# Cross-attention and routed experts: the weighted sum of values in two halves between score tiles, and two shifted pairs between the projections

### What does this kernel compute?

```python
x = x + _L0_xattn_ref(_layernorm(x), ctx_1024, ctx_1024, mask, ...)      # "layer 0" of the attention rounds
x = x + _L0_ffn_ref(_layernorm(x), gate_w, w1, w2)                       # 8 experts, 64 top tokens per batch and expert, gelu
x = x + _L1_xattn_ref(_layernorm(x), ctx_1024, ctx_1024, ..., decay)     # "layer 1"
x = x + _L1_ffn_ref(_layernorm(x), ...)                                  # self-attention ("layer 2"), then 8 experts, top 2, relu

scores = einsum('bhqd,bhkd->bhqk', q, k) / sqrt(hd)                      # masked, or decay added
attn = softmax(scores, axis=-1)
ctx = einsum('bhqk,bhkd->bhqd', attn, v)
return ctx @ Wo + bo
```

### Which lines change?

On TensorE, `shifted` for pairs 0 and 1 goes between the two projections. `weigh` is called once for each key tile, and each of the sixteen gaps between score tiles gets one item: in even steps one `shifted`, in odd steps one half of `weigh`. On ScalarE, the exponentials of pairs 0 and 1 stand between the read-outs of the two projections, the first split of queries and keys (`high_parts`) follows the second read-out, and the second (`middle_parts`) follows the exponential of pair 3 and no longer that of pair 2. On VectorE each transposition of weighted values (`turn_group`) comes one score tile later. No instruction's size changes, and none is added or dropped.

```diff
--- before.py
+++ after.py
@@ -835,6 +835,13 @@
                     act.wait_ge(g_split, 2 * q.n + 1)
                     nc.scalar.copy(QKP[1], QKFLAT).then_inc(a_split, 1)
 
+                def exponential(pr):
+
+                    act.wait_ge(p_st, 8 * t.n + pr + 1)
+                    wait(act, p_pv, QUADS * t.n + pr // 2 - 1)
+                    nc.scalar.activation(PT[pr % 4].rearrange("p h a t -> p (h a t)"),
+                                         PTT[pr % 2][:, :, :].rearrange("p h k -> p (h k)"), ACT.Exp).then_inc(a_exp, 1)
+
                 if la is not None:
                     r = la % 2
                     if isinstance(q.n, int) and q.n % NB == 0:
@@ -854,24 +861,22 @@
                     wait(act, g_split, 2 * q.n)
                     for i, w in enumerate(projections(la)):
                         if i == 1:
+                            if lc is not None:
+                                exponential(0)
+                                exponential(1)
                             act.wait_ge(p_a, 4 * q.n + 3)
                         bias = BQ4[r] if w == 0 else BQK[r][:, 1]
                         for c in range(CT):
                             ins = nc.scalar.activation(QK32[:, w, c, :], PS[1 - i][:, c * T:(c + 1) * T], ACT.Identity,
                                                        bias=bias[:, c:c + 1], scale=0.25 if w == 0 else 1.0)
                         ins.then_inc(a_bank, 1)
+                    high_parts()
                     if lc is None:
-                        high_parts()
                         middle_parts()
                 if lc is not None:
-                    for pr in range(NH // 2):
-                        act.wait_ge(p_st, 8 * t.n + pr + 1)
-                        wait(act, p_pv, QUADS * t.n + pr // 2 - 1)
-                        nc.scalar.activation(PT[pr % 4].rearrange("p h a t -> p (h a t)"),
-                                             PTT[pr % 2][:, :, :].rearrange("p h k -> p (h k)"), ACT.Exp).then_inc(a_exp, 1)
-                        if pr == 0 and la is not None:
-                            high_parts()
-                        if pr == 2 and la is not None:
+                    for pr in range(0 if la is None else 2, NH // 2):
+                        exponential(pr)
+                        if pr == 3 and la is not None:
                             middle_parts()
                         if lr is not None and pr == (3 if lr == 0 else 4):
                             router_input(routed(lr, t.n - 1), lr)
@@ -1195,16 +1200,15 @@
                 score(0, 0)
                 score(0, 1)
                 score(1, 0)
+                score(1, 1)
                 if lc is not None:
                     turn_group(0)
-                score(1, 1)
                 score(2, 0)
                 score(2, 1)
                 score(3, 0)
+                score(3, 1)
                 if lc is not None:
                     turn_group(1)
-                score(3, 1)
-                if lc is not None:
                     h = Steps(dve, v_ot, HEAD_STEPS * t.n + 2)
                     invert(h)
                 score(4, 0)
@@ -1214,9 +1218,9 @@
                 if lc is not None:
                     turn_back(h, t, 0)
                 score(5, 0)
+                score(5, 1)
                 if lc is not None:
                     turn_group(2)
-                score(5, 1)
                 score(6, 0)
                 if lp == 2:
                     dve.wait_ge(p_a, 4 * (z.n - 1) + 1)
@@ -1225,11 +1229,11 @@
                 if lp == 2:
                     norm_apply(st, 0, XNS, rows, 1, powers + 1, v_xn)
                 score(7, 0)
-                if lc is not None:
-                    turn_group(3)
                 if lr is not None and ls is not None:
                     read_logits()
                 score(7, 1)
+                if lc is not None:
+                    turn_group(3)
                 if lr is not None and ls is None:
                     read_logits()
                 negmax_and_last_heads()
@@ -1527,15 +1531,16 @@
                                      start=False, stop=True, skip_group_check=True)
                 ins.then_inc(p_st, 1)
 
-            def weigh(t, lc, j):
-
-                pe.wait_ge(a_exp, 8 * t.n + 2 * j + 2)
-                wait(pe, v_ot, HEAD_STEPS * t.n + (-3, 1, 2, 6)[j])
-                for a in range(TT):
-                    for g in range(4):
-                        ins = mm(PO[32 * g:32 * g + 32, 0:T], VA[t.par][:, a, 4 * j + g, :],
-                                 PT[(2 * j + g // 2) % 4][:, g % 2, a, :], start=(a == 0), stop=(a == TT - 1))
-                ins.then_inc(p_pv, 1)
+            def weigh(t, j, a):
+
+                if a == 0:
+                    pe.wait_ge(a_exp, 8 * t.n + 2 * j + 2)
+                    wait(pe, v_ot, HEAD_STEPS * t.n + (-3, 1, 2, 6)[j])
+                for g in range(4):
+                    ins = mm(PO[32 * g:32 * g + 32, 0:T], VA[t.par][:, a, 4 * j + g, :],
+                             PT[(2 * j + g // 2) % 4][:, g % 2, a, :], start=(a == 0), stop=(a == TT - 1))
+                if a == TT - 1:
+                    ins.then_inc(p_pv, 1)
 
             def body(t, lp, la, ls, lc, lo):
                 lr = routes(lo)
@@ -1577,20 +1582,28 @@
                 if la is not None:
                     wait(pe, v_bank, before)
                     project(q, la, 0)
-                    project(q, la, 1)
                 if lc is not None:
                     pe.wait_ge(s_nml[t.par], 16 * (t.m + 1))
                     shifted(t, lc, 0)
                     shifted(t, lc, 1)
+                if la is not None:
+                    project(q, la, 1)
+                if lc is not None:
                     for pr in range(NH // 2):
                         if ls is not None:
                             scores(t.next(), pr, 0, before, projected)
-                        if pr + 2 < NH // 2:
-                            shifted(t, lc, pr + 2)
-                        if pr % 2:
-                            weigh(t, lc, pr // 2)
+                        if pr % 2 == 0:
+                            if pr + 2 < NH // 2:
+                                shifted(t, lc, pr + 2)
+                        else:
+                            weigh(t, pr // 2, 0)
                         if ls is not None:
                             scores(t.next(), pr, 1, before, projected)
+                        if pr % 2 == 0:
+                            if pr + 3 < NH // 2:
+                                shifted(t, lc, pr + 3)
+                        else:
+                            weigh(t, pr // 2, 1)
                         if lr is not None and pr == (2 if lr == 0 else 3):
                             router_turn(y, lr)
                         if lr is not None and pr == (4 if lr == 0 else 5):
```

### Where does the old version spend its time?

How to read it: one execution, slowest core, us unless ns; L and a number is a source line. 1 busy time by engine, 2 the same in 40 slices (tenths; PEclk the granted TensorE clock), 3 DMA queues, 4 the chain that set the end, 5 groups by cost and what they waited for, 6 DMA issues and landing times.

```text
span 1258.2 us, 18559 instructions
## 1 busy us (share of the span) xinstructions
PE 1091.7 (87%) x6616; PEld 734.5 (58%) x6616; DVE 595.6 (47%) x2176; ACT 415.3 (33%) x576; POOL 404.0 (32%) x352
## 2 busy tenths in 40 slices
PE   3699998837999999979999999889887289999995
PEld 3356565424666688846666666556553146666665
DVE  4677876563000000266777766878775701111111
ACT  2254444312222211324443445544543032222220
POOL 4353433005143444322211223323320141344433
PEclk9699999867999999979999999999988589999998
DMA  6734554422144333462343322345362032434421
GB/s 178 194 90 132 139 138 115 147 63 72 58 153 149 125 126 101 121 160 86 110 113 108 78 77 77 102 123 132 93 177 86 30 96 68 142 126 120 135 80 39
DMA packets 94640, 140.29 MB, mean 111 GB/s; under 512 B 17560, under 2 KB 74719, under 8 KB 94548
## 3 DMA queue, kind: packets, MB, share of 16 engines
q1 hardware_dynamic: 85332, 114.52, 31.8%
q0 software_dynamic: 9216, 24.58, 6.3%
HBM read 103.41 MB, written 35.66 MB: 111 GB/s over the span
## 4 chain that ended last, share of the span: by engine, by line
PE 70%; DVE 13%; issue 6%; ACT 4%; DMA 4%; POOL 1%; SPq 1%; POOLq 0%; DVEq 0%; ACTq 0%
PE PTT L1684 18%; PE PS L1699 8%; PE PO L1536 8%; PE PS L1477 6%; PE PTT L1521 5%; DVE JUNK L1175 4%; PE PS L1500 4%; PE PM L1699 4%; PE PO L1699 4%; PE PS L1485 3%; PE PM L1561 3%; ACT XINT L870 2%; PE PTT L1519 2%; PE PTT L1526 2%; DVE MX L1170 2%
## 5 line engine op out<-in xcount | busy, mean ns | idle before, releaser
L1684 PE MATMUL PTT<-YALL,WREG 128*128 128x512 f32 (+1 forms) x576 | 227.9, 555 | 3.7 <-issue 2.9
L870 ACT ACTIVATE XINT<-PTT 128x1024 f32<-128x1024 f32 x192 | 191.4, 1025 | 109.4 <-PE PTT L1521 74.7
L1500 PE MATMUL PS<-STK 96*128 96x256 bf16 x768 | 144.1, 290 | 47.2 <-DVE MX L1175 28.0
L1684 PEld LDWEIGHTS PTT<-YALL,WREG 128*128 128x128 f32 x576 | 111.1, 194 | 112.0 <-issue 108.2
L649 POOL TENSOR_TENSOR RSTD<-VE,POWH 128x2 f32<-128x2 f32 x48 | 34.4, 716 | 392.2 <-DVE VE L1010 391.9
L1521 PE MATMUL PTT<-STK 99*128 99x256 bf16 (+1 forms) x768 | 142.0, 284 | 20.6 <-ACT XINT L870 15.5
L1500 PEld LDWEIGHTS PS<-STK 96*128 96x128 bf16 x768 | 58.6, 101 | 128.7 <-DVE MX L1175 62.4
L1699 PE MATMUL PS<-WREG,STK 128*128 128x256 f32 x512 | 113.0, 379 | 0.0
L1521 PEld LDWEIGHTS PTT<-STK 99*128 99x128 bf16 (+1 forms) x768 | 74.6, 101 | 59.4 <-ACT XINT L870 26.0
L1175 DVE CUSTOM_DVE_ANT_0 JUNK<-PS,XINT 128x256 bf16<-128x256 f32 x256 | 94.2, 418 | 31.2 <-PE PS L1500 29.5
L1699 PEld LDWEIGHTS PS<-WREG,STK 128*128 128x128 f32 x512 | 97.4, 190 | 18.2 <-issue 5.7
(11 more groups left out here) (195 smaller groups left out, 1613.2 us busy)
## 6 DMA issues: line engine op xcount, KB each, us to landing
WREG<-in_w SPq DMA_DIRECT2D x32, 1024.0 KB, 6.2
query_key_parts<-QKP SPq DMA_DIRECT2D x24, 768.0 KB, 3.7
STK<-query_key_parts SPq DMA_DIRECT2D x96, 192.0 KB, 3.5
STK<-query_key_parts SPq DMA_DIRECT2D x96, 128.0 KB, 3.5
STK<-query_key_parts SPq DMA_DIRECT2D x96, 64.0 KB, 3.8
YALL<-in_ctxT SPq DMA_DIRECT2D x16, 256.0 KB, 3.1
WQKV<-in_wqkv SPq DMA_DIRECT2D x3, 768.0 KB, 5.1
Xall<-in_x SPq DMA_DIRECT2D x8, 256.0 KB, 6.7
```

Of the source, the lines that this page charges most:

```text
L870: nc.scalar.activation(PT[pr % 4].rearrange("p h a t -> p (h a t)"), PTT[pr % 2][:, :, :].rearrange("p h k -> p (h k)"), ACT.Exp).then_inc ...
L1500: ins = mm(bk[:, h * T:(h + 1) * T], QS[q.par][0:KSTK, 2 * hp + h, a * P:(a + 1) * P], KS[q.par][0:KSTK, 2 * hp + h, :], start=True, stop= ...
L1684: ins = mm(PTT[k % 4 // 2][:, k % 2, 0:cols.stop - cols.start], W1[par][:, c, f * P:(f + 1) * P], ZT[par][:, c, cols], start=(c == 0), sto ...
```

### What were the times without the change?

| | |
|---|---|
| device time, median of 3 runs | 1256.94 us (1254.52 to 1257.68) |
| profiled execution, its own time | 1260.48 us |
| span in the profile | 1258.2 us |
| granted TensorE clock, mean | 0.936 of full speed |
| TensorE matmuls busy | 1091.7 us, 87% |
| VectorE busy | 595.6 us, 47% |
| ScalarE busy | 415.3 us, 33% |
| GpSimd busy | 404.0 us, 32% |
| `scores` matmuls (L1500) | 768, 144.1 us |
| `shifted` matmuls on the stacks (L1521) | 768, 142.0 us |
| `weigh` matmuls (L1536) | 1536, 107.4 us |
| exponentials (L870) | 192, 191.4 us |

### What did the forecast say?

TensorE carries most of the chain but stalls; VectorE's own work, hardly smaller than a round's loop, limits the gain. 31 us removed less 17 us of new wait gave 14 us faster, 1243 us, range 1225 to 1261.

### What happened to the run time?

Run time went up by 1.3%.

The change made the kernel slower: 1273.76 us median (1269.9 to 1276.65) against 1257.31 us, a ratio of 1.0133 with a 95% interval of 1.0102 to 1.0165. The profiled execution took 1269.9 us (span 1267.7 us), against 1260.48 us (span 1258.2 us) before; it is the fastest of its four runs, so the two traces differ by only 9.5 us, and the medians by 16.5 us.

What follows compares the result with a forecast made beforehand.

Steps and rivals of the forecast that it cites:

- 31 us of gain: TensorE in the 24 attention rounds: 60% of 51.8 us of waits on score-bank reads and exponentials counted as removed.
- 17 us for the new wait: TensorE after the first projection: about 1 us waiting for the negated maxima in each of 20 rounds, 17 of 20 us counted.
- the strongest way to a slower kernel: The new wait lowers TensorE's granted clock, near 1.6 us per dip; all 20 rounds add 32 us, giving 1275; held unlikely in full.
- The change adds no work: Attention rounds: the change was taken to add no work, so no cost was set against the gain for it.
- other waits that could lower the clock go: TensorE: the disappearance of other waits was a reason to hold the full clock loss unlikely; no size given.
- a steadier supply of score tiles: Gaps between score tiles: one item in each gives VectorE steadier supply; part of the 31 us gain, no separate size.

### Why was the prediction wrong?

The forecast was 1243 us, 14 us faster; measured were 1273.76 us, 16.5 us slower. The main cause of the slower kernel is TensorE's wait for the negated maxima, which a DMA brings. The DMA used to land while both projections ran. With two shifted pairs between the projections TensorE needs the maxima one projection (1.7 us) earlier and stands still. In the changed kernel with this wait taken away (the first two pairs use the stack without the maxima, which leaves the softmax of four heads out) the time was 1235.56 us, and over the twenty rounds with both projections it spent 513.3 us where the change spends 541.1 and the kernel before 529.2: the wait costs 27.8 us, and the rest of the change gains 15.9 us.

Two terms of the forecast's sum, 31 us of gain less 17 us for the new wait, were mis-sized. Over the twenty rounds the forecast's 14 us of gain became 11.9 us of loss; some 15 us of this difference come from the gain and some 11 us from the wait.

1. The wait was seen, and put at about 1 us in each of twenty rounds, 17 us in all. The forecast took the landing of the maxima from one round of the kernel before, in which the pairs could start 3.8 us after the transposition of the maxima, and held it to stay as it was. For the kernel before that was fair: the first pair stood 4.64 us behind the transposition in rounds 1 to 5 and waited for nothing, and the trace's records of the semaphore put the landings of rounds 0 to 5 at 3.5 to 4.35 us. In the changed kernel they land later in rounds 1 to 4, at 4.2 to 6.1 us (round 5: 4.0), and the transfers ahead of them have moved closer: in round 2 of layer 0 the issues of the stack loads end 1.3 us before the transposition, where they ended 2.4 us before it. The waits of the twenty rounds come to 20.4 us, unevenly: 0.4 us in most of layer 1, where the DMA engines are at most 0.30 busy from the transposition to the first pair, and 1.2 to 3.3 us in layer 0, where they are 0.71 to 0.99 busy and the first pair starts up to 6.4 us after the transposition. With what followed from the wait (the next point, and a start 0.16 us later after each) it came to 27.8 us. By an estimate from the two kernels' records, the landings of the kernel before would leave some 12 us of waits and 3 us of later starts, near the forecast's 17 us.

2. The clock, named as the strongest way to a slower kernel at 1.6 us a dip and 32 us for all twenty rounds, had the right size of one dip and the wrong number of them. In the profiled run two of the six layer-0 rounds dropped behind waits of 2.06 and 2.92 us, at 1.7 us each (the stretch from the first shifted pair to the first score tile takes 4.95 us there and 3.27 us in the others), and one of layer 2, at 1.5 us, behind a wait of 1.75 us. One wait of 3.29 us passed without a drop. This is 5 us of the 27.8 us. That the measured 1273.76 us lies close to the 1275 us which the forecast gave for 20 dips is a coincidence.

3. "The change adds no work" failed. No instruction is added, but a weighing in two halves takes about 1.32 us of TensorE's time where the whole took 1.10, 21 us for 96. The Trainium skill says in "TensorEngine Tiling (Array Packing)", section "Key Properties", that changing the tiling mode drains the engine. The trace is in keeping with that. `weigh` works on 32 columns of the array for each head, the score tiles on all 128, and twice as many changes were made; the weighing is entered at 0.31 us where items of one mode follow each other at 0.22, and half of it takes 0.57 us where the whole took 1.01. The weighing also changes from bf16 to fp32, but that change alone costs nothing that can be seen: a projection in fp32, on all 128 columns, starts 0.22 us behind the bf16 item before it. With the weighing in halves, and VectorE's transpositions of its results one score tile later, as the only change, the kernel took 1267.96 us, 9 us more than before. In the full change most of this hides behind VectorE: with the weighing whole again the time fell only 4 us, to 1269.47 us, with intervals that overlap.

4. The gain was put at 60% of 51.8 us of waits on score banks and exponentials, 31 us. These waits fell by 20.6 us, 40%, while TensorE's busy time rose by 9.3 us; the time gained, with the wait for the maxima taken away, was 15.9 us. The loop of a layer-0 round, from its first score tile to the projection of the values, went from 16.81 us only to 16.51 us, and with the weighing whole to 16.40 us, where TensorE waited for VectorE again. Not all of the 15.9 us are fewer waits: the granted clock over rounds 15 to 21 was 0.96 before and 0.99 in the kernel without the wait, as the prediction had thought possible when it said that other waits that could lower the clock go.

5. That a steadier supply of score tiles is itself a gain wasn't borne out. One item in each gap, with the projections and the first exponentials as before, gave 1270.11 us: TensorE waited 27.5 us for exponentials, against 17.7 before. What helps, as far as the runs separate it, is the earlier exponentials: with the pairs between the projections, and ScalarE's order that goes with it, as the only change the loop of a layer-0 round fell from 16.81 to 16.13 us, below the full change's, while the exposed wait brought the time to 1270.04 us.

Placing the DMA of the maxima on a queue of its own didn't help (1279.62 us, 34.5 us of waits for the maxima against 31.4). The Trainium skill, "DMA: Bandwidth & Descriptors", section "Issuing engines are not separate DMA queues", says that DMAs issued by ScalarE, SyncE or GpSimd run on the same 16 DMA engines and interleave there; the run is in keeping with it. Whether fewer bytes in that stretch, or the splits of queries and keys in their old place, would bring the maxima earlier wasn't tried. So the traffic as the cause of their late landing rests on comparisons: of layers 0 and 1, and of the kernels before and after.

### What carries over to other kernels?

Work that looks like it only fills an engine may be the cover of a DMA: before an item moves ahead of it, take the DMA's time from issue to landing in the busiest stretch and not in a quiet one, and compare it with what is left of the cover. Then ask which other transfers the same change moves next to it, since a landing read from the old kernel holds only for the old traffic (here 3.7 us became 5.7). Splitting a group of matmuls that use column tiles pays its entry and exit again with every piece. Where two parts of a change each look harmless, time them alone, and time the whole without its suspected cost: here a gain of 16 us in the rounds concerned was hidden by what was exposed (28 us).

### What did the runs show of the hardware?

- A 24 KB transfer within SBUF, with its fixed steps, took 3.4 to 3.5 us from the transposition on TensorE to the first matmul that needs it with the DMA engines up to 0.3 busy, and 4.3 to 6.4 us in rounds 1 to 5 of layer 0, with them 0.71 to 0.99 busy. Busy share alone doesn't tell the time: in the kernel before, round 3 had 0.87 and its maxima landed after 3.7 us.
- A second hardware queue for it left the wait as it was (1.4 to 3.5 us in layer-0 rounds, against 1.2 to 3.3).
- A stop of TensorE of 1.75 us was followed by a fall of the clock from 2.4 to 1.2 GHz, and so were stops of 2.06 and 2.92 us, but one of 3.29 us was not, in the same kernel.
- An entry into matmuls on column tiles cost TensorE about 0.09 us, and half a group of 16 took 0.57 us where the whole took 1.01; a change from bf16 to fp32 on all 128 columns cost nothing that can be seen.
- The four kernels with the exposed wait scatter more on the whole: from the fastest to the slowest of four runs 6.8 us for the change, 11.6 with the pairs between the projections alone, 9.4 with the weighing whole and 8.0 with the own queue, against 1.7, 5.5 and 4.4 us for the three kernels without it; the kernel before had 6.1 and 6.3 us over seven runs each.
